# A graph kernel's attention: three rolled loops written out over all 403 chunks

## What was changed

On TensorE, ScalarE, VectorE and SyncE the loop over the chunks is gone: every chunk's instructions are written out, with constant addresses and constant counts in the waits. VectorE read 13 bases in one place, at the head of each turn of the loop (8 for the turn's chunks, 5 for those still under way); now it reads one base a chunk, ahead of the stage `maximum`, and holds it for the stages that follow up to five chunks later. Bases are clamped below at 0 as well when they are computed, and the check of the register's bounds is left out. The branch for graphs whose chunks span over 32 nodes is as before. GpSimd's instructions are as before.

```diff
-        def chunks(eng, stages, load_bases=None):
-            def run(f, c, k, turn, base):
-                f(c, k % SLOTS, turn, *([base[k + LOOK]] if load_bases else []))
-            base = [None] * LOOK + list(load_bases(0, SLOTS)) if load_bases else None
-            for u in range(SLOTS):
+        def unrolled(stages):
+            for i in range(CH + max(lag for _, lag in stages)):
                 for f, lag in stages:
-                    if u >= lag:
-                        run(f, u - lag, u - lag, 0, base)
-            with eng.Fori(1, TURNS) as i:
-                base = load_bases(i * SLOTS - LOOK, SLOTS + LOOK) if load_bases else None
-                for u in range(SLOTS):
-                    for f, lag in stages:
-                        run(f, i * SLOTS + (u - lag), u - lag, i if u >= lag else i - 1, base)
-            left = CH - TURNS * SLOTS
-            base = load_bases(TURNS * SLOTS - LOOK, left + LOOK) if load_bases else None
-            for u in range(left + max(lag for _, lag in stages)):
-                for f, lag in stages:
-                    if u - lag < left:
-                        run(f, TURNS * SLOTS + u - lag, u - lag, TURNS if u >= lag else TURNS - 1, base)
+                    c = i - lag
+                    if 0 <= c < CH:
+                        f(c, c % SLOTS, c // SLOTS)
         run_buf = cut(0, 2, CHUNK, of=scratch)
...
                 link(nc.vector.tensor_reduce(bs[:, GRP:], raw_max, AX, ALU.max))
-                nc.vector.tensor_scalar(bs[:, 0:GRP], spread[:, 0:GRP], float(N - 1), None, ALU.min).then_inc(s_bases, 1)
+                nc.vector.tensor_scalar(bs[:, 0:GRP], spread[:, 0:GRP], float(N - 1), 0.0, ALU.min,
+                                        ALU.max).then_inc(s_bases, 1)
                 dve.wait_ge(s_basetr, 1)
                 nc.vector.tensor_copy(bs_t[0:2 * GRP, :], bank[4][0:2 * GRP, 0:P]).then_inc(s_basetr, 1)
...
         product_bank = bank[6:8]
-        def load_bases(start, n):
+        def load_base(c):
             return nc.values_load_multi_w_load_instructions(
-                base_int[0:1, bass.ds(start, n)], engines=[mybir.EngineType.DVE], min_val=0, max_val=N - 1)[1]
+                base_int[0:1, c:c + 1], engines=[mybir.EngineType.DVE], min_val=0, max_val=N - 1,
+                skip_runtime_bounds_check_because="the chip clamps a chunk's first node to 0 and N - 1")[1][0]
         def block_stats(b):
...
                             sp.wait_ge(ea_under, 16 * n)
                             sp.sem_inc(ea_landed[u], 16)
                         with sp.If(wide < 1):
-                            with sp.Fori(0, TURNS) as i:
-                                for u in range(SLOTS):
-                                    sp.wait_ge(ea_turned, i * SLOTS + u + 1)
-                                    sp.dma_start(ea_slot[:, u, :], per_chunk[:, bass.ds(i * SLOTS + u, 1), :]
-                                                 .rearrange("p c f -> p (c f)")).then_inc(ea_landed[u], 16)
-                            for c in range(TURNS * SLOTS, CH - 1):
+                            for c in range(CH - 1):
+                                u = c % SLOTS
                                 sp.wait_ge(ea_turned, c + 1)
-                                sp.dma_start(ea_slot[:, c % SLOTS, :], per_chunk[:, c, :]).then_inc(ea_landed[c % SLOTS], 16)
+                                sp.dma_start(ea_slot[:, u, :], per_chunk[:, c, :]).then_inc(ea_landed[u], 16)
                             sp.wait_ge(ea_turned, CH)
                             load_last((CH - 1) % SLOTS)
                         with sp.Else():
...
                                                     ALU.add).then_inc(merged, 1)
                         with dve.If(wide < 1):
-                            chunks(dve, [
-                                (lambda c, u, t, base: compare_tops(c, u, base), 4),
-                                (lambda c, u, t, base: negate(c, u), 3),
-                                (lambda c, u, t, base: scale_parts(c, u, base), 5),
-                                (lambda c, u, t, base: raise_top(c, u, base), 4),
-                                (lambda c, u, t, base: merge(c, base), 5),
-                                (lambda c, u, t, base: own_parts(c, c, u, col(dst_rel, c), base, landed_at(t), c + 1), 1),
-                                (lambda c, u, t, base: diagonals(c, u), 3),
-                                (lambda c, u, t, base: mask(c, u), 1),
-                                (lambda c, u, t, base: maximum(c, u), 2)], load_bases)
+                            base = [None] * CH
+                            def fetch_base(c, u, turn):
+                                base[c] = load_base(c)
+                            unrolled([
+                                (lambda c, u, t: compare_tops(c, u, base[c]), 4),
+                                (lambda c, u, t: negate(c, u), 3),
+                                (lambda c, u, t: scale_parts(c, u, base[c]), 5),
+                                (lambda c, u, t: raise_top(c, u, base[c]), 4),
+                                (lambda c, u, t: merge(c, base[c]), 5),
+                                (lambda c, u, t: own_parts(c, c, u, dst_rel[:, c, :], base[c], landed_at(t), c + 1), 1),
+                                (lambda c, u, t: diagonals(c, u), 3),
+                                (lambda c, u, t: mask(c, u), 1),
+                                (fetch_base, 0),
+                                (lambda c, u, t: maximum(c, u), 2)])
                         with dve.Else():
                             dve.sem_inc(gen_free, 1)
                             with dve.Fori(0, CH) as c:
...
                             nc.scalar.copy(edge_score[:, u % 2, :], attr_bank[:, S0:S0 + J * HEADS]).then_inc(score_saved, 1)
                         with act.If(wide < 1):
-                            chunks(act, [
+                            unrolled([
                                 (lambda c, u, t: save_score(c, u), 1),
                                 (lambda c, u, t: save(c, u), 4),
                                 (lambda c, u, t: exp(c, u), 3),
...
                         with pe.If(wide < 1):
                             pe.sem_inc(summed_up, SLOTS)
                             pe.sem_inc(ea_turned, SLOTS)
-                            chunks(pe, [(lambda c, u, t: sum_up(c, u), 4),
+                            unrolled([(lambda c, u, t: sum_up(c, u), 4),
                                         (lambda c, u, t: turn_probs(c, u), 3),
                                         (lambda c, u, t: turn_attr(c, u, t * 16 + 16), 0),
                                         (lambda c, u, t: spread_sums(c, u), 3),
```

More of the change, by code:

```diff
@@ L34 @@
 SLOTS = 8
-LOOK = 5
 TILE = 125
@@ L56, in gnn_program @@
     CH = -(-E // CHUNK)
-    TURNS = (CH - 1) // SLOTS
     GRP = -(-CH // P)
```

## The program it belongs to

```python
h_src = h[src]; h_tgt = h[tgt]                      # h = node_features @ W_node.T, 4 heads of 32
att = jnp.sum(jnp.concatenate([h_src, h_tgt, e], axis=-1) * a, axis=-1)
att = jnp.where(att > 0, att, 0.2 * att)
m = jnp.maximum(jax.ops.segment_max(att, tgt, num_segments=num_nodes), 0.0)
ex = jnp.exp(att - m[tgt])
denom = segment_sum(ex, tgt) + (num_edges - deg)[:, None] * jnp.exp(-m)
h_prime = segment_sum((ex / denom[tgt])[:, :, None] * h_src, tgt)
```

## Where the time went without the edit

| what | us |
|---|---|
| time, median of 3 (lowest, highest) | 5017.05 (5015.20, 5018.24) |
| profiled execution: its time | 5010.53 |
| profiled execution: span | 5008.4 |
| busy in the span: PE | 3858.0 (77%) |
| busy in the span: DVE | 2749.1 (55%) |
| busy in the span: ACT | 1966.5 (39%) |
| busy in the span: POOL | 1771.5 (35%) |

### Its profile

One profiled execution on the slowest core, in us unless ns is written; L12 is line 12 of the kernel. 1 busy time (PEld: TensorE's weight loads), 2 busy tenths in 40 slices (PEclk: granted clock), 3 DMA queues, 4 the chain that ended last, 5 costly groups with the idle time before them and its releaser, 6 DMA issues. The chain is left out here.

```text
span 5008.4 us, 104691 instructions
## 1 busy us (share of the span) xinstructions
PE 3858.0 (77%) x35615; PEld 3682.5 (74%) x35615; DVE 2749.1 (55%) x9696; ACT 1966.5 (39%) x5304; POOL 1771.5 (35%) x1743
## 2 busy tenths in 40 slices
PE   2999999997999979999656666666666666666666
PEld 2899999996999969999546666666665656666664
DVE  5899999997000020000446666666666666666666
ACT  3444444444000020000225555555555555555553
POOL 3111101100000000000037766767766767767670
PEclk7999999998999989999768888888888888888887
DMA  4333333334677737777232222222222222222221
GB/s 143 149 154 142 160 144 151 160 134 181 253 283 282 283 161 283 283 283 283 78 88 73 70 70 71 70 67 72 70 68 71 71 68 71 71 68 70 69 67 54
DMA packets 185308, 674.64 MB, mean 135 GB/s; under 512 B 49600, under 2 KB 133429, under 8 KB 166226
## 3 DMA queue, kind: packets, MB, share of 16 engines
q1 hardware_dynamic: 124978, 549.73, 28.7%
q0 software_dynamic: 55984, 120.52, 10.4%
q10 hardware_dynamic: 4080, 0.54, 0.1%
HBM read 503.56 MB, written 167.08 MB: 134 GB/s over the span
## 5 line engine op out<-in xcount | busy, mean ns | idle before, releaser
L625 POOL DMA_INDIRECT arena<-att_rows,idx_all x1612 | 1609.3, 998 | 772.7 <-issue 453.7
L673 PE MATMUL bank<-arena 128*128 128x128 f32 (+1 forms) x14406 | 1769.1, 278 | 5.1 <-PEq L596 5.1
L673 PEld LDWEIGHTS bank<-arena 128*128 128x128 f32 x14406 | 1671.7, 192 | 5.6 <-issue 5.6
L1724 PE MATMUL bank<-work,arena 128*128 128x128 f32 x3224 | 570.3, 332 | 826.0 <-DVE mid L1547 783.8
L1724 PEld LDWEIGHTS bank<-work,arena 128*128 128x128 f32 x3224 | 491.1, 233 | 851.9 <-ACT work L1634 430.0
L656 DVE BATCH_NORM_STATS2 stats<-mid 128x6 f32<-128x128 f32 (+1 forms) x147 | 42.6, 290 | 1111.5 <-ACT mid L715 1111.5
L968 ACT COPY arena<-bank 128x392 f32<-128x392 f32 x782 | 379.6, 486 | 634.5 <-PE bank L898 633.6
L898 PE MATMUL bank<-work 128*128 128x98 bf16 x9375 | 523.1, 208 | 96.3 <-DVE work L744 70.4
L898 PEld LDWEIGHTS bank<-work 128*128 128x128 bf16 x9375 | 477.3, 98 | 122.8 <-DVE work L744 87.5
L744 DVE TENSOR_TENSOR work<-work,scratch 128x1568 bf16<-128x1568 bf16 x588 | 536.9, 968 | 0.0
L1354 POOL MEMSET mid<- 128x6282 f32 x1 | 5.3, 5333 | 1424.4 <-POOLq L596 1424.4
(11 more groups left out here) (216 smaller groups left out, 5192.5 us busy)
## 6 DMA issues: line engine op xcount, KB each, us to landing
arena<-adjacency SPq DMA_DIRECT2D x98, 3136.0 KB, 10.3
adjacency<-arena SPq DMA_DIRECT2D x49, 3136.0 KB, 9.7
scratch<-in_edge_attr SPq DMA_DIRECT2D x402, 128.0 KB, 2.1
arena<-att_rows,idx_all POOLq DMA_INDIRECT x1612, 2.5
att_rows<-work SPq DMA_DIRECT2D x25, 128.9 KB
work<-in_x SPq DMA_DIRECT2D x25, 125.0 KB
x_rows<-work SPq DMA_DIRECT2D x25, 125.0 KB
work<-x_rows SPq DMA_DIRECT2D x25, 125.0 KB
```

Source lines behind the costliest of these rows:

```text
L625: pool.indirect_dma_start(out=out_rows[:, j, 0:width], out_offset=None, in_=table, in_offset=bass.IndirectOffsetOnAxis(ap=chunk_idx[:, j:j ...
L673: ins = nc.tensor.matmul(agg_bank[b % 2][:, 0:n], h_nodes[:, i, :], source[:, i, 0:n], start=(i == 0), stop=False)
L1724: ins = nc.tensor.matmul(bank[4 + d][:, 0:P], rows[:, u, j, 0:P], prob_turned[:, d, j * P:(j + 1) * P], start=(j == 0), stop=(j == J - 1))
```

## Forecast, written ahead of the run

Loop heads stop all compute engines; without them GpSimd's gathers bound at 5.12 us a chunk. At 5.2 us, 403 chunks take 2096 us, 218 us less, with a few us back for an even drain: 4795 us, range 4740 to 4880.

## Timing with the edit

The kernel now needs 4.3% less time.

The changed kernel takes 4800.16 us (median of 4 runs, 4784.84 to 4807.73) against 5016.12 us for the kernel before, run beside it: a ratio of 0.9567, 95% interval [0.9542, 0.9592], 216 us less. The profiled span falls from 5008.4 to 4804.9 us, by 203.5 us; the profiled execution is the longest of the changed kernel's four. Four loops were written out, for SyncE's went beside those of the three compute engines.

What follows compares the result with a forecast made beforehand.

Steps and rivals of the forecast that it cites:

- Reads or branch: Ahead of each loop turn VectorE idles 6.74 us, where 13 first nodes are read into registers and the branch is taken.
- About 5 us a head, 250 us in 50 heads: VectorE's idle time at each loop head, 6.74 us against 1.92 us between heads: about 5 us each, some 250 us.
- The next bound: GpSimd's four gathers a chunk: 1609.3 us busy plus 453.7 us idle, 2063 us, 5.12 us a chunk; 250 us gain at most.
- 5.2 us a chunk: Attention pace after the change, allowing for imperfect overlap and the register read: 403 chunks in 2096 us, 218 us less.
- a more even drain: The pipeline drains evenly once the loops are gone, which gives a few us back.
- The way to the other side: Register reads block VectorE's queue about 0.5 us, instruction streams arrive late: 5.9 us a chunk, about 5075 us; slower: chance 0.04.

## Review

### Why the prediction was right, and what its terms measured

The forecast was 4795 us (4740 to 4880); 4800.16 us was measured.

**The cause.** The kernel before lost its time in one place: once in 8 chunks VectorE's queue read 13 bases (the first nodes of the chunks' windows) into registers (2.94 us) and checked their bounds (3.6 us), while VectorE (6.7 us) and, behind it, the other compute engines stood still (TensorE 8.25 us ahead of its next product). This is the main cause, and it was shown from both sides: with VectorE's loop put back alone the changed kernel took 5012.48 us, the time of before, and with VectorE alone written out the kernel before took 4805.13 us.

**Reads or branch.** The forecast named both the reads and the branch as what fills the stop. It is the reads and their checks: with every engine written out and the reads still in bulk, the stop was 6.13 us instead of 6.74 us and the kernel took 5097.68 us. The Trainium skill says in "Runtime: NRT & Kernel Launch", section "Instruction fetch mechanics", that a taken branch which leaves the window already fetched breaks the sequential prefetch, and gives it as one reason to write kernels out in full. VectorE's loop shows at most a small cost of that kind, the 0.6 us by which the stop is shorter without it. On TensorE, ScalarE and SyncE none shows: keeping their loops gave 4805.13 us against 4800.16 us. But the gathers set the pace in both, so up to 0.12 us a chunk, about 1 us a turn, could hide there (an estimate, from 5.25 us a chunk and the 5.13 us that were left with fewer gathers).

**About 5 us a head, 250 us in 50 heads.** The forecast took the stop of 6.74 us less one wait of 1.92 us between stops. With one gather in four left out the changed kernel ran at 5.13 us a chunk, against 5.76 us before: 0.62 us a chunk, 5.0 us for 8 chunks, 250 us over 403. The term held as a mean. Single turns of the kernel before took 48.6 and 43.5 us, that is 7.5 and 2.4 us above the 41.1 us of 8 such chunks, for the same stop; that one pair of rows gave nearly the mean is in part luck.

**The next bound.** The forecast had GpSimd's gathers as the bound that takes a part of the 250 us back, and that is what happened: VectorE waits 418.7 us for them. GpSimd waits for no slot any more, and its gathers and the gaps between them fill the attention. The size was low. The forecast took 1609.3 us busy plus 453.7 us of "issue", 5.12 us a chunk, and measured was 5.25. The 453.7 us hold only the gaps whose releaser was "issue"; where GpSimd waited for a slot, the same gap of 0.30 us was within a wait put down to TensorE. Without these waits all 1612 gaps count: 1612 x 0.30 = 484 us, measured 491.3. Gathers also took 1009 ns for 998. The Trainium skill advises in "Perfetto Trace Analysis", section "GPSIMD Engine Instruction", to time GpSimd's instructions by the spacing of their starts rather than by their reported length; this trace agrees in that the undisturbed gathers of the kernel before start 1.25 us apart with 0.94 us reported, and the spacing holds the gap that the sum left out in part. It has to be the mean spacing: in the changed kernel that is 2117.4 / 1612 = 1.31 us, as some gathers are reported with 1.2 us and more, and four times 1.25 us would have given only 5.0 us a chunk.

**5.2 us a chunk.** The forecast added 0.08 us to its bound for imperfect overlap and the register read. Measured was 5.25 us with nothing added to the true bound. A read takes 0.304 us and hides. So two sizes were off and the sum came out near, by luck: bound 0.13 us too low, addition 0.08 us too high. The few us that a more even drain was to give back did not come: the span fell by 203.5 us, exactly the shift of VectorE's last chunk.

**The way to the other side.** The forecast gave a small chance to reads that block the queue 0.5 us each on the path, and to instruction streams that arrive late. (Its 5.9 us a chunk would be about 5080 us when added to 5017 us, and not 5075 us.) Neither happened: a read took 0.304 us. With checks kept, a read and its check take 0.304 + 0.190 + 0.023 = 0.52 us of the queue, and the kernel took 4819.18 us. VectorE's waits for "issue" (time with nothing to wait for that shows) in the changed attention come to about 7 us.

**What the forecast left out.** It took the pace between heads as fixed. It isn't: the chunks go with TensorE's granted clock. With the loops kept and only the bounds checks taken out, the stops shrank by 189 us and the kernel by 83 us, as the granted clock fell from 0.85 to 0.81 in the middle of the attention; turns of 8 chunks with the same stop took 41.4 us at a clock of 0.92 and 46.1 us at 0.70. In the changed kernel this did not decide, as the gathers set the pace; its clock in the same stretch is 0.83, and with VectorE alone written out it was 0.81 for nearly the same time.

### What to carry to other kernels

Where an idle time has the releaser "issue" and returns with the period of a loop, look at that engine's queue before blaming the branch: here 6.5 us of a stop of 6.7 us were a load of 13 registers and 13 bounds checks, and writing out the engine that had them gave the whole gain. Whether it need be written out is not shown: a loop kept on VectorE with one read a chunk was not run. Put single register reads ahead of a wait the engine has anyhow; at the head of a loop, clamp the data instead of checking each value (83 us here). Before promising the whole stop, add up the engine that catches up during it, taking the mean spacing of its starts when nothing holds it, and expect the gain to end there.

### What the runs showed of the hardware

- A load of 13 registers from SBUF took 2.94 us on VectorE's queue, a load of one 0.304 us: (2.943 - 0.304) / 12 = 0.22 us for each further one. Each bounds check took a register operation of 0.183 us and an assertion of 0.023 us, 0.28 us with the gaps.
- TensorE's granted clock in the attention (3000 to 4500 us) was 0.85 before, 0.83 after, 0.81 with shorter stops in the loops, and 0.79 with bulk reads and no branch. The last two kernels hold stops of about 3 and 6 us, so the length of the stop alone does not order them. What does is open; the last one took 86 us more than the kernel before.
- Neither does it take a long stop for the clock to fall: in the kernel before TensorE was granted full clock at 3519 us, stood idle 1.58 us ahead of the product at 3520.82 us, and from 3521 us the granted clock was 0.50. The eight matmul records of that product took 1.96 us, those of the product before it 1.16 us.
- Written-out instruction streams on TensorE, ScalarE, VectorE and SyncE side by side cost nothing visible: VectorE's waits for "issue" come to about 7 us in 403 chunks, ScalarE's to about 14 us and TensorE's to under 1 us.
- A taken branch of VectorE's loop and the register operation behind it took 0.4 us from its start to the next load's (3501.0 to 3501.4 us).
